# Two graph layers on one core: sums of squares as columns of two instead of rows of 256

## The edit

Per batch, the two products with ones stationary and 256 columns of `fold_h` or `fold_l` streamed become four products in which a 128x128 half of `fold_h` or `fold_l` is stationary and two columns of ones are streamed. Their result is two equal columns per half, of which ScalarE reads the first, straight from PSUM. VectorE's picking of the diagonal, the tiles `ssq_diag` and `ssq` and the semaphore `ssq_halves` are gone; `y_lo` moves up into the place of the picking. The single-column sums of the last two batches go to columns 2 and 3 of their bank.

```diff
@@ TensorE
             def sum_squares(b):
                 if b.bank_reused:
-                    pe.wait_ge(ssq_halves, 2 * b.b)
+                    pe.wait_ge(norm_ready, b.b)
                 pe.wait_ge(fold_l_ready, b.b + 1)
-                nc.tensor.matmul(ps_ssq[:, 0], ones[:, 0:P], fold_h[b.slot][:], start=True, stop=False)
-                nc.tensor.matmul(ps_ssq[:, 0], ones[:, 0:P], fold_l[b.slot][:], start=False, stop=True).then_inc(sum_done, 1)
+                for t in range(T):
+                    cut = slice(t * P, (t + 1) * P)
+                    nc.tensor.matmul(ps_ssq[:, t, 0:2], fold_h[b.slot][:, cut], ones[:, 0:2], start=(t == 0), stop=False)
+                    last = nc.tensor.matmul(ps_ssq[:, t, 0:2], fold_l[b.slot][:, cut], ones[:, 0:2], start=False, stop=(t == 1))
+                last.then_inc(sum_done, 1)
...
-            pe.wait_ge(ssq_halves, 2 * (B - 2))
+            pe.wait_ge(norm_ready, B - 2)
...
-            row_sums(ps_ssq[:, 0, 0:T], (fold[(B - 2) % RING],))
+            row_sums(ps_ssq[:, 0, 2:2 + T], (fold[(B - 2) % RING],))
@@ ScalarE
             def row_norm(b):
-                act.wait_ge(ssq_halves, 2 * b.b + 2)
-                nc.scalar.activation(norm[b.slot][:], ssq[b.slot][:], ACT.Sqrt).then_inc(norm_ready, 1)
+                act.wait_ge(sum_done, b.b + 1)
+                nc.scalar.activation(norm[b.slot][:], ps_ssq[:, :, 0], ACT.Sqrt).then_inc(norm_ready, 1)
@@ VectorE
-            def pick_sums(b):
-                dve.wait_ge(sum_done, b.b + 1)
-                for t in range(T):
-                    nc.vector.tensor_tensor_reduce(out=ssq_diag[b.slot][:, t], in0=ps_ssq[:, 0, t * P:(t + 1) * P],
-                                                   in1=ident[:], scale=1.0, scalar=0.0, op0=ALU.mult, op1=ALU.add,
-                                                   accum_out=ssq[b.slot][:, t:t + 1]).then_inc(ssq_halves, 1)
@@ VectorE, step
-                pick_sums(b3)
+                y_lo(b0)
                 if b4:
                     variance_2(b4)
-                y_lo(b0)
                 x1T_lo(b1)
                 invert_norm(b3)
@@ VectorE, after the loop
             x1T_lo(batch(B - 1))
-            pick_sums(batch(B - 3))
             dve.wait_ge(st2_halves, 2 * (B - 4) + 2)
```

More of the change, by code:

```diff
@@ L111, in gnn_two_layers @@
         fold_h, fold_l = ring("fold_h", [P, N], F32R), ring("fold_l", [P, N], F32R)
-        ssq_diag = ring("ssq_diag", [P, T, P])
         r2 = ring("r2", [P, T, D])
@@ L120, in gnn_two_layers @@
         shift1, shift2 = ring("shift1", [P, T]), ring("shift2", [P, T])
-        ssq, norm, inv_norm = ring("ssq", [P, T]), ring("norm", [P, T]), ring("inv_norm", [P, T])
+        norm, inv_norm = ring("norm", [P, T]), ring("inv_norm", [P, T])
         ps_y, ps_h, ps_x1T, ps_g = bank("ps_y"), bank("ps_h"), bank("ps_x1T"), bank("ps_g")
@@ L162, in gnn_two_layers @@
         xb_ready, r_ready, s_ready = sem("xb_ready"), sem("r_ready"), sem("s_ready")
-        sq_ready, fold_ready, ssq_halves = sem("sq_ready"), sem("fold_ready"), sem("ssq_halves")
+        sq_ready, fold_ready = sem("sq_ready"), sem("fold_ready")
         norm_ready, inv_norm_ready = sem("norm_ready"), sem("inv_norm_ready")
@@ L416, in _ @@
             pe.wait_ge(sq_ready, B + 1)
-            row_sums(ps_ssq[:, 1, 0:T], (s_sq[last.slot][:, 0], s_sq[last.slot][:, 1]))
+            row_sums(ps_ssq[:, 1, 2:2 + T], (s_sq[last.slot][:, 0], s_sq[last.slot][:, 1]))
             pe.wait_ge(r_ready, B)
@@ L584, in _ @@
             nc.scalar.activation(s_sq[last.slot][:, 1], s[last.slot][:, 1], ACT.Square).then_inc(sq_ready, 1)
-            row_norm_of_column(batch(B - 2), ps_ssq[:, 0, 0:T])
-            row_norm_of_column(batch(B - 1), ps_ssq[:, 1, 0:T])
+            row_norm_of_column(batch(B - 2), ps_ssq[:, 0, 2:2 + T])
+            row_norm_of_column(batch(B - 1), ps_ssq[:, 1, 2:2 + T])
             std_2(batch(B - 2))
```

## What the kernel has to compute

```python
def gnn_two_layers(x, adj, weight, bias, Wq, Wk, Wv):   # x: (32, 256, 256), adj and weights: (256, 256)
    y = einsum('nm,bmd->bnd', adj, x)
    x = layernorm(x + einsum('bnd,do->bno', y, weight) + bias)
    q = einsum('bnd,ed->bne', x, Wq)
    k = einsum('bnd,ed->bne', x, Wk)
    v = einsum('bnd,ed->bne', x, Wv)
    rel = einsum('bnd,bmd->bnm', q, k)
    rel = adj.T[None] * rel
    rel = rel / norm(rel, axis=2, keepdims=True)        # the change acts on this norm
    return layernorm(x + einsum('bnm,bmd->bnd', rel, v))
```

## The kernel as it stood

| what | before |
|---|---|
| median of 3 runs | 323.87 us (323.55 to 325.08) |
| the profiled execution, its own time | 322.38 us |
| its span in the profile | 320.4 us |
| TensorE matmuls (PE) busy | 309.6 us, 97%, 2541 instructions |
| VectorE (DVE) busy | 258.6 us, 81%, 805 instructions |
| ScalarE (ACT) busy | 196.8 us, 61%, 423 instructions |
| GpSimd (POOL) busy | 204.4 us, 64%, 227 instructions |
| granted TensorE clock, mean | 0.992 |
| 40 slices, PE busy in tenths | 7699999999999999999999999999999999999992 |

### Its profile

One profiled execution on the slowest core, in us unless ns is written; L12 is line 12 of the kernel. 1 busy time (PEld: TensorE's weight loads), 2 busy tenths in 40 slices (PEclk: granted clock), 3 DMA queues, 4 the chain that ended last, 5 costly groups with the idle time before them and its releaser, 6 DMA issues.

```text
span 320.4 us, 8010 instructions
## 1 busy us (share of the span) xinstructions
PE 309.6 (97%) x2541; PEld 306.3 (96%) x2541; DVE 258.6 (81%) x805; ACT 196.8 (61%) x423; POOL 204.4 (64%) x227
## 2 busy tenths in 40 slices
PE   7699999999999999999999999999999999999992
PEld 6699999999999999999999999999999999999992
DVE  2586878889987787898778789877878887788895
ACT  4466666666566766666676666667666666665560
POOL 3616556667667667766766776676677667667543
PEclk9799999999999999999999999999999999999998
DMA  7500101201122110211111011111101111100013
GB/s 180 180 35 0 36 3 65 68 34 36 65 68 66 69 51 17 64 65 65 65 65 42 24 65 65 65 65 65 36 30 65 65 65 65 65 33 2 33 38 129
DMA packets 10577, 18.56 MB, mean 58 GB/s; under 512 B 1153, under 2 KB 2177, under 8 KB 10561
## 3 DMA queue, kind: packets, MB, share of 16 engines
q1 hardware_dynamic: 10192, 17.83, 16.0%
q0 software_dynamic: 80, 0.26, 0.8%
q10 hardware_dynamic: 288, 0.26, 0.2%
HBM read 9.96 MB, written 8.39 MB: 57 GB/s over the span
## 4 chain that ended last, share of the span: by engine, by line
PE 83%; issue 7%; POOL 5%; DMA 2%; ACT 1%; POOLq 1%; SPq 1%; ACTq 0%
PE ps_x1T L247 5%; PE ps_y L228 4%; PE ps_y L232 4%; PE ps_g L232 4%; PE ps_g L228 4%; PE ps_g L236 4%; PE ps_y L236 4%; PE ps_h L236 4%; PE ps_h L232 4%; PE ps_h L228 4%; PE ps_v L228 4%; PE ps_v L236 4%; PE ps_v L232 4%; PE ps_o L232 4%; PE ps_o L236 4%
## 5 line engine op out<-in xcount | busy, mean ns | idle before, releaser
L851 POOL TENSOR_TENSOR x_l<-x_in,x_h 128x512 fp32r<-128x512 f32 x32 | 42.0, 1313 | 74.9 <-ACT x_h L431 74.9
L874 POOL TENSOR_TENSOR s_l<-s,s_h 128x512 fp32r<-128x512 f32 x31 | 40.2, 1298 | 10.9 <-ACT s_h L478 8.5
L659 DVE CUSTOM_DVE_ANT_0 ssq_diag<-ps_ssq,ident 128x128 f32<-128x128 f32 x60 | 15.1, 289 | 39.3 <-PE ps_ssq L314 39.3
L857 POOL TENSOR_TENSOR xb<-x_in,bias_in 128x512 f32<-128x512 f32 x32 | 41.3, 1290 | 8.5 <-DMA bias_in<-in_L_gnn_bias_dram 3.9
L451 ACT ACTIVATE x<-r,shift,rstd 128x256 f32<-128x256 f32 x63 | 34.5, 595 | 19.0 <-DVE shift L626 18.5
L466 ACT CAST gT_h<-ps_g 128x512 fp32r<-128x512 f32 x32 | 18.8, 587 | 30.0 <-PE ps_g L236 30.0
L867 POOL TENSOR_SCALAR x<-r,rstd,shift 128x256 f32<-128x256 f32 x62 | 34.3, 562 | 2.8 <-DVE shift L699 2.7
L478 ACT CAST s_h<-s 128x512 fp32r<-128x512 f32 x31 | 19.3, 622 | 24.6 <-DVE s L653 24.6
L888 POOL TENSOR_TENSOR fold_l<-fold,fold_h 128x256 fp32r<-128x256 f32 x30 | 22.2, 740 | 15.5 <-ACT fold_h L488 15.5
L437 ACT CAST yT_h<-ps_y 128x512 fp32r<-128x512 f32 x32 | 18.7, 585 | 20.6 <-PE ps_y L236 20.4
L228 PE MATMUL ps_rel<-gT_h,x1T_h 128*128 128x256 f32 x126 | 27.9, 303 | 0.0
(11 more groups left out here) (138 smaller groups left out, 1021.4 us busy)
## 6 DMA issues: line engine op xcount, KB each, us to landing
x_in<-in_x_dram SPq DMA_DIRECT2D x32, 256.0 KB, 2.6
out_dram<-x SPq DMA_DIRECT2D x31, 256.0 KB, 2.0
w_in<-in_L_gnn_weight_dram SPq DMA_DIRECT2D x1, 256.0 KB, 3.3
bias_in<-in_L_gnn_bias_dram POOLq DMA_DIRECT2D x1, 256.0 KB, 8.2
wv_in<-in_L_gnn_Wv_dram SPq DMA_DIRECT2D x1, 256.0 KB, 8.0
wq_in<-in_L_gnn_Wq_dram SPq DMA_DIRECT2D x1, 256.0 KB, 7.3
wk_in<-in_L_gnn_Wk_dram SPq DMA_DIRECT2D x1, 256.0 KB, 8.3
adj_in<-in_adj_dram ACTq DMA_DIRECT2D x1, 128.0 KB, 2.3
```

Source lines behind the costliest of these rows:

```text
L851: nc.gpsimd.tensor_tensor(x_l[b.slot][:], x_in[b.slot][:], x_h[b.slot][:].bitcast(F32), ALU.subtract).then_inc(x_l_ready, 1)
L857: nc.gpsimd.tensor_tensor(xb[b.slot][:], x_in[b.slot][:], bias_in[:], ALU.add).then_inc(xb_ready, 1)
L874: nc.gpsimd.tensor_tensor(s_l[b.slot][:], s[b.slot][:], s_h[b.slot][:].bitcast(F32), ALU.subtract).then_inc(s_l_ready, 1)
```

## Measured

Change in run time: +1.2%.

The changed kernel takes 328.25 us (median of 4 runs, 327.29 to 329.5) against 324.48 us (median of 4, 323.55 to 325.92) for the kernel before: a ratio of 1.0115, with a 95% interval of 1.006 to 1.0169. It is slower by 3.8 us.

The account below looks back on a forecast made before the run. The prediction took TensorE's issue pace to bound the kernel. Unhidden weight loads, 4.2 to 6.3 us over 30 batches, taken at the lower end less a little, gave plus 3.9 us: 327.8 us, range 324.6 to 330.4.

Parts of the forecast that it names:

- A short product costs 0.09 to 0.11 us whatever its columns: TensorE's four new sum products: each was priced at 0.09 to 0.11 us, the next weight load being no longer hidden.
- 0.14 to 0.21 us more per batch: TensorE's sum products per batch: four short ones at 0.37 to 0.44 us against 0.23 us for the two before.
- 30 batches of it, 4.2 to 6.3 us, less a little: Whole kernel: the loss per batch over 30 batches, lower end less a little for faster type and filled gaps: plus 3.9 us.
- I count nothing for the work taken from VectorE: Steady part: removing VectorE's 60 picks, 15.1 us, gains nothing, since that work ends before a wait on TensorE anyway.
- Nothing at the end: End of the kernel: no gain from the dropped picks, since TensorE issues without a pause through the last pick's step.
- The way to the other side: Rival: cheaper loads, short products every 0.05 us, four in 0.20 us, kernel 322.6 us; chance 0.12 for faster by over 0.5%.

## Looking back

### Why the prediction was right, and where its steps were off

A step is here the distance between the first sum products of two successive batches; there are 29, from the first to the 30th batch, which is called the stretch. In the kernel before, 16 of them were plain (9.30 us), 12 long (9.46 to 9.51 us), and the last, behind the loop, took 8.0 us.

**The main cause.** The kernel got slower because TensorE, which sets its pace, got four products of two columns per batch, each of which costs a weight load of 128 columns that nothing hides, in place of two products of 256 columns that hid theirs. With the products changed and all else as before, the kernel took 327.62 us against 324.93, and the stretch 273.87 us against 270.78. With everything changed but the products, plain steps were back at 9.30 us from 9.49. The dose settles what in the products costs: 128 columns streamed instead of two changed nothing (9.50 us a step), 32 stationary columns instead of 128 brought the four products from 0.37 us down to 0.12.

**Forecast and measured.** 327.8 us was forecast, in a range of 324.6 to 330.4; 328.25 was measured. The mechanism was the one forecast, an unhidden load per short product. That the middle came out within 0.5 us is in part luck: the loss per batch was put too low, and waits that took up part of it were not known; the two nearly cancel.

**"A short product costs 0.09 to 0.11 us whatever its columns": right, and 0.11 was the price.** It was read from sums with a single column of fp32 near the end, and held for the fp32r products too: 0.11 us each. The 0.09 us was a mean over four rows, of which the second starts 0.03 us after the first and the others 0.11 us apart, for those sums and for the new products alike. The Trainium skill, "TensorE: Matmul & The Clock Gate", section "LDWEIGHTS (loading the stationary operand)", gives a load in nanoseconds as the stationary columns over 1.2; by estimate 107 ns for 128, 27 ns for 32. The traces come near it, with 0.11 us between the starts of loads of 128 columns and 0.03 us for 32.

**"0.14 to 0.21 us more per batch": right, 0.19.** The lower end, which the forecast took, was too low. The four products do start within the 0.37 us that it was built on (366 ns in the trace, against 235 for the two before). But a row of short products leaves part of its price to what follows, and that was left out: the four transposes behind them went from 0.36 to 0.41 us. The kernel before showed this behind its four single-column sums, where two products of 256 columns took 0.31 us in place of 0.24:

```profile
310.96 0.48 PE L228 MATMUL ps_o<-v_h,s_h 128*128 128x256 f32 x2
311.27 0.40 PE L232 MATMUL ps_o<-v_l,s_h 128*128 128x256 f32 x2
```

**"30 batches of it, 4.2 to 6.3 us, less a little": the step that was off.** At the full price the 28 steps that are not the last would be 5.2 us longer; the stretch grew by 3.43 us. The forecast's "less a little" gave two grounds, a faster type and VectorE's earlier release filling gaps. Neither showed: the price was the same 0.11 us for both types, and with VectorE's picking gone but its order kept and the products as before, the kernel took 324.64 us against 324.93. The ground is that 12 of the 29 steps of the kernel before were 0.16 to 0.21 us longer than plain ones, together 2.3 us, most of it a wait of 0.12 to 0.18 us right ahead of the transposes, in which TensorE's new work ran for free. Those 2.3 us went, and 0.5 us of long steps stayed in the changed kernel: 5.2 less 2.3 plus 0.5 is 3.4. One product of 256 columns added to the kernel before showed it: plain steps grew by 0.12 us, the long ones of the loop not at all, and the kernel by 1.9 us instead of 3.6. With the products alone, no long step was left. The page had hidden this: TensorE's busy digits read 9 throughout, and its products showed no idle time there, because the wait is as short as the modelled tail of the product before it. The waits of the weight loads, asked for by themselves, show 1.5 us in 8 waits ahead of the transposes.

**"I count nothing for the work taken from VectorE": right for the work, wrong for its order.** The picks' 15.1 us of VectorE time bought nothing, their idle time moved to the next instruction. But `y_lo` (the low part of y) moved ahead of `variance_2` (the second layer's variance) with them. That delays the variance, ScalarE's chain behind it and, where a turn of the loop ends, the transposes. Taken without the new products it cost 1.2 us (325.49 against 324.25); with `variance_2` ahead of `y_lo` again, the kernel took 324.64 us against 324.93 of before. In the full change at most the 0.34 us between the stretches of the products alone (273.87) and of the whole change (274.21) can be seen of it, since TensorE's longer steps fill most of that wait: three steps took 28.33 us without the new products and 28.48 us with the products alone. The order alone was not put back in the whole change, so how much of the 0.34 us it made stays open.

**"Nothing at the end": right.** Behind the 30th batch the two profiles take 16.97 and 17.05 us.

**The way to the other side** was a load twice as quick, 0.05 us. The measured 0.11 us rules it out.

### What to carry to other kernels

Price a product on a full TensorE by the larger of its streaming and the next one's weight load: here a load of 128 stationary columns took 0.11 us, about as long as 256 fp32r columns streamed (0.12), so turning 2 x 256 columns with a fixed stationary operand into 4 x 2 columns with loads of their own lost time although it streams 64 times fewer columns. Where short products stand in a row, count to the first long product behind them, or read the starts of the loads: the starts of the four products alone showed 0.37 us, and 0.05 us more stood behind them. A busy engine may still hold short waits, which starts of records show and the idle time of its products doesn't; list the steps' lengths before multiplying a difference by their number, since added work runs free in the long ones and removed work only lengthens the wait. When an instruction is dropped from an engine, check what takes its place in the order: two instructions that change places can shift three other engines.

### What the runs showed of the hardware that was not expected

- A kernel that had VectorE's picking taken away, its root read from PSUM and two VectorE instructions swapped was slower: 1.005 (1.0022 to 1.0078).
- Transposes of 128x128 fp32 keep the pace of the products with two fp32r columns: three starts of 0.11 us each, then 0.03 us to the product of 256 columns behind them, which gives way only after 0.20 us instead of 0.12. Their weight-load records are shorter all the same (median 140 ns in the kernel before, against 189 ns for the sums): the length of such a record isn't its price.
- The instruction that ends VectorE's step (`shift` of the first layer) has a record of 1.27 to 1.29 us at each of the seven turns of the loop and 0.16 us in the other steps of the loop, in all eight kernels. It is as long in six written-out steps, five ahead of the loop and one behind it, so the turn by itself isn't the cause. What it is made of wasn't tested.
- ScalarE's normalisation starts 0.04 us after VectorE's record ends in the kernels that keep the picks, and in most steps 0.12 us after it in those without them, whose root reads PSUM. Why stays open.
